# A convolution over five audio frames: the 64-row remainder of the even frames, high and low halves in one product of 128 rows

## The edit

For the even frames the 64 used rows of xb are kept twice in a new tile: rows 0 to 63 hold the high half (a further ScalarE copy ahead of the one of xb_hi) and rows 64 to 127 the low half (a further VectorE subtraction ahead of the one of xb_lo). The weights of these 64 rows are put twice into w_both, by two ScalarE copies at the beginning. One product of 128 rows in the second pass then stands for the fourth products of the first and of the second pass; the fourth product of the third pass reads 64 rows in place of 96. Par 0 has 11 products per batch in place of 12; par 1 stays as it was.

```diff
--- before.py
+++ after.py
@@ -38,6 +38,7 @@
 XW = P + SPAN * PB
 WPAD = D + P + SPAN * PF
 X_DMAS = 5
+HB = 2 * PB
 
 KC = HID // P
 CH = C // 2
@@ -80,6 +81,7 @@
 
         w_hi = sb("w_hi", [P, 2, SPAN + 1, C], F32R)
         w_lo = sb("w_lo", [P, 2, SPAN + 1, C], F32R)
+        w_both = sb("w_both", [P, C], F32R)
         fc1_t = sb("fc1_t", [C, HID])
         fc1_hi = sb("fc1_hi", [P, HID], F32R)
         fc1_lo = sb("fc1_lo", [P, HID], F32R)
@@ -90,6 +92,7 @@
         xa_lo = [sb(f"xa_lo{u}", [P, NPX + 1], F32R) for u in range(2)]
         xb_hi = [sb(f"xb_hi{u}", [SPAN * PB, NPE], F32R) for u in range(2)]
         xb_lo = [sb(f"xb_lo{u}", [SPAN * PB, NPE], F32R) for u in range(2)]
+        xb_both = [sb(f"xb_both{u}", [P, NPE], F32R) for u in range(2)]
         y = sb("y", [C, (B - 1) * T + TPAD])
         bn = sb("bn", [C, 2 * B + 1, 6])
         bn_part = sb("bn_part", [C, 2])
@@ -183,6 +186,7 @@
         wb_ok = sem("wb_ok")
         wt_tr = sem("wt_tr")
         w_hi_ok, w_lo_ok = sem("w_hi_ok"), sem("w_lo_ok")
+        w_both_ok = sem("w_both_ok")
         x_tr = sem("x_tr")
         x_hi_ok, x_lo_ok = sem("x_hi_ok"), sem("x_lo_ok")
         xa0_tr, xa0_hi_ok = sem("xa0_tr"), sem("xa0_hi_ok")
@@ -332,6 +336,7 @@
                 pool.memset(xa_lo[u][:, NPX:NPX + 1].bitcast(FP32), 0.0)
                 pool.memset(xb_hi[u][:, NP:NPE].bitcast(FP32), 0.0)
                 pool.memset(xb_lo[u][:, NP:NPE].bitcast(FP32), 0.0)
+                pool.memset(xb_both[u][:, NP:NPE].bitcast(FP32), 0.0)
             pool.memset(y[:, B * T:], 0.0)
             pool.memset(zt[:, :, :, NPE:], 0.0)
             pool.memset(e[:, :, T:], 1.0)
@@ -433,23 +438,31 @@
                 for par in range(2):
                     if not (isinstance(b, int) and b == 0):
                         pe.wait_ge(y_ok, 2 * b - 1 + par)
-                    k = 0
+                    k, count = 0, 3 * (SPAN + 1) - (par == 0)
                     for w, (xa, xb), ready in ((w_hi, (xa_hi, xb_hi), x_hi_ok), (w_hi, (xa_lo, xb_lo), x_lo_ok),
                                                (w_lo, (xa_hi, xb_hi), None)):
                         first = isinstance(b, int) and b == 0 and par == 0 and k == 0
                         if par == 0 and ready is not None and not first:
                             pe.wait_ge(ready, b + 1)
+                        if par == 0 and ready is None and isinstance(b, int) and b == 0:
+                            pe.wait_ge(x_hi_ok, 1)
                         if ready is None and isinstance(b, int) and b == 0:
                             pe.wait_ge(w_lo_ok, par + 1)
                         for s in range(SPAN + 1):
                             if s < SPAN:
                                 lhs, rhs = w[:, par, s, :], xa[u][:, s:s + NPE]
+                            elif par == 0 and xa is xa_lo:
+                                lhs, rhs = w_both[:, :], xb_both[u][:, :]
+                                if isinstance(b, int) and b == 0:
+                                    pe.wait_ge(w_both_ok, 2)
+                            elif par == 0 and w is w_hi:
+                                continue
+                            elif par == 0:
+                                lhs, rhs = w[0:HB, par, s, :], xb[u][0:HB, :]
                             else:
-                                if first:
-                                    pe.wait_ge(x_hi_ok, 1)
                                 lhs, rhs = w[0:SPAN * PB, par, s, :], xb[u][:, :]
                             last = nc.tensor.matmul(y_ps[:, par, 0:NPE], lhs, rhs,
-                                                    start=(k == 0), stop=(k == 3 * (SPAN + 1) - 1))
+                                                    start=(k == 0), stop=(k == count - 1))
                             k += 1
                         if first:
                             transpose_w(1)
@@ -732,6 +745,7 @@
                     if not (isinstance(b, int) and b == 1):
                         act.wait_ge(y_mm, 2 * b - 2)
                     nc.scalar.activation(xa_hi[u][:, 0:NPX], xa_ps, ACT.Copy)
+                nc.scalar.activation(xb_both[u][0:HB, 0:NP], xb_ps[0:HB, :], ACT.Copy)
                 nc.scalar.activation(xb_hi[u][:, 0:NP], xb_ps, ACT.Copy).then_inc(x_hi_ok, 1)
 
             def relu(b):
@@ -742,6 +756,10 @@
 
             weights_hi(0)
             frames_hi(0, 0)
+            act.wait_ge(w_hi_ok, 1)
+            for at in (0, HB):
+                nc.scalar.activation(w_both[at:at + HB, :], w_hi[0:HB, 0, SPAN, :].bitcast(FP32), ACT.Copy)\
+                  .then_inc(w_both_ok, 1)
             weights_hi(1)
             frames_hi(1, 1)
             act.wait_ge(bias_in, 16)
@@ -909,6 +927,8 @@
                 nc.vector.tensor_tensor(xa_lo[u][:, 0:NPX], xa_ps, xa_hi[u][:, 0:NPX].bitcast(FP32), ALU.subtract)
                 if isinstance(b, int) and b == 0:
                     dve.wait_ge(x_hi_ok, 1)
+                nc.vector.tensor_tensor(xb_both[u][HB:P, 0:NP], xb_ps[0:HB, :],
+                                        xb_hi[u][0:HB, 0:NP].bitcast(FP32), ALU.subtract)
                 nc.vector.tensor_tensor(xb_lo[u][:, 0:NP], xb_ps, xb_hi[u][:, 0:NP].bitcast(FP32), ALU.subtract)\
                   .then_inc(x_lo_ok, 1)
 
```

## The program it belongs to

```python
g = x[:, idx, :].reshape(B, L - 4, 5 * 80)      # five neighbouring frames of 80 features, B = 8, L = 750
y = relu(einsum('blk,ok->blo', g, W) + b)       # 128 channels
h = (y - mean) * rsqrt(var + EPS) * gamma + beta   # mean, var over batch and frames
h = h + attention(layernorm(h))
h = h + ffn(layernorm(h))                       # Haar bands, two linear layers with a gelu
```

## Baseline

| what | value |
|---|---|
| median time of 3 runs (lowest to highest) | 205.31 us (204.79 to 205.59) |
| profiled execution: own time, span of the trace | 205.55 us, 203.7 us |
| TensorE (PE) busy in the span | 195.0 us, 96% |
| VectorE (DVE) / ScalarE (ACT) busy | 130.1 us, 64% / 120.1 us, 59% |
| mean granted TensorE clock | 0.995 |
| chain that ended last, share of L451 (context products) | 16% |
| stretch of the context products (first to last start) | 7.3 to 45.5 us |

### Profiler output for the unedited kernel

The page is one execution under the profiler, slowest core; times in us unless marked ns, Lnnn a source line. Parts: engine busy times, 40 slices in busy tenths (PEclk is TensorE's granted clock), DMA queues, the critical chain, the costliest instruction groups (busy, mean ns, idle before and its releaser), DMA issues.

```text
span 203.7 us, 4063 instructions
## 1 busy us (share of the span) xinstructions
PE 195.0 (96%) x1354; PEld 160.3 (79%) x1354; DVE 130.1 (64%) x462; ACT 120.1 (59%) x216; POOL 42.6 (21%) x63
## 2 busy tenths in 40 slices
PE   7999999998899999799999999999999999999991
PEld 2999999994369969669869879779689699756651
DVE  1454444446726385998996797796846614569893
ACT  3453444325776673979389296394592798279530
POOL 2000000001322356263552622331110200020000
PEclk9999999999999999999999999999999999999997
DMA  5463530000000524404333134003006000004336
GB/s 145 102 171 60 117 78 14 0 0 2 2 3 0 101 53 75 84 2 80 77 72 62 24 77 79 0 0 77 2 3 77 0 2 3 0 0 150 124 124 207
DMA packets 34216, 11.46 MB, mean 56 GB/s; under 512 B 27128, under 2 KB 34136, under 8 KB 34200
## 3 DMA queue, kind: packets, MB, share of 16 engines
q1 hardware_dynamic: 33510, 10.61, 23.9%
q10 hardware_dynamic: 690, 0.65, 1.0%
HBM read 3.48 MB, written 3.06 MB: 32 GB/s over the span
## 4 chain that ended last, share of the span: by engine, by line
PE 71%; DVE 13%; POOL 5%; issue 3%; DMA 3%; ACT 3%; DVEq 1%; SPq 1%; POOLq 0%; ACTq 0%
PE bank L583 20%; PE bank L451 16%; PE bank L567 5%; PE bank L566 5%; PE bank L568 5%; PE bank L615 4%; PE bank L404 3%; PE bank L602 2%; PE bank L603 2%; DVE z L1054 2%; POOL h_halves L369 2%; PE bank L421 1%; DMA ht_halves<-h_halves 1%; DMA zt<-z_split 1%; PE bank L426 1%
## 5 line engine op out<-in xcount | busy, mean ns | idle before, releaser
L583 PE MATMUL bank<-z,e 128*128 128x129 f32 (+1 forms) x576 | 68.1, 276 | 0.0
L583 PEld LDWEIGHTS bank<-z,e 128*128 128x128 f32 (+1 forms) x576 | 66.7, 190 | 0.9
L790 ACT ACTIVATE e<-bank,shift_c 128x746 f32<-128x746 f32 x48 | 42.4, 882 | 28.7 <-PE bank L568 26.4
L566 PE MATMUL bank<-zt 128*128 128x373 f16 x94 | 30.3, 322 | 1.5 <-DMA zt<-z_split 1.4
L567 PE MATMUL bank<-zt 128*128 128x373 f16 x96 | 30.9, 322 | 0.1
L568 PE MATMUL bank<-zt 128*128 128x373 f16 x96 | 30.9, 322 | 0.0
L842 ACT ACTIVATE g<-bank,fc_bias 128x374 f32<-128x374 f32 x32 | 15.7, 574 | 10.9 <-PE bank L603 10.9
L740 ACT ACTIVATE y<-bank,bias_c 128x373 f32 (+1 forms) x16 | 9.1, 572 | 20.0 <-PE bank L451 20.0
L388 POOL TENSOR_TENSOR ln_rstd<-ln_var,minus_half 128x6 f32<-128x6 f32 x8 | 10.7, 1337 | 44.3 <-DVE ln_mean L1017 44.3
L918 DVE BATCH_NORM_STATS2 bn<-y (+1 forms) x16 | 8.8, 549 | 17.1 <-ACT y L740 17.1
L805 ACT ACTIVATE n<-h,ln_off,ln_rstd 128x128 f32<-128x128 f32 x48 | 19.3, 483 | 0.0
(11 more groups left out here) (144 smaller groups left out, 304.0 us busy)
## 6 DMA issues: line engine op xcount, KB each, us to landing
out<-r SPq DMA_DIRECT2D x7, 256.0 KB
xin<-in_x SPq DMA_DIRECT2D x8, 160.0 KB
out<-r SPq DMA_DIRECT2D x7, 117.0 KB
xin<-in_x SPq DMA_DIRECT2D x8, 74.4 KB
xin<-in_x SPq DMA_DIRECT2D x16, 32.0 KB
fc_rows<-in_L_ffn_fc_w SPq DMA_DIRECT2D x1, 256.0 KB, 3.2
out<-r ACTq DMA_DIRECT2D x1, 256.0 KB
xin<-in_x SPq DMA_DIRECT2D x8, 29.2 KB
```

Source lines behind the costliest of these rows:

```text
L566: nc.tensor.matmul(dst, w_hi_z, zt[:, par, 0, 0:NP], start=True, stop=False)
L583: last = nc.tensor.matmul(o_ps[:, par, j * (C + 1):(j + 1) * (C + 1)], e[0:rows, k, tile_cols(i):tile_cols(i) + P], z[zu][0:rows, k, :], s ...
L790: nc.scalar.activation(e[:, i, 0:T].rearrange("p (a n) -> p a n", a=2), s_bufs[i % 3 if b >= 2 else i % 2], ACT.Exp, bias=shift_c[:, :]).t ...
```

## Expected

TensorE was taken to bound the stretch where the change acts. The sum was 205.3 + 0.35 (additions less saved products) + about 1.9 (64-row product) = 207.6 us, range 205.2 to 208.6 us.

## Timing with the edit

The edit cost 1.7% of the run time.

The changed kernel takes 208.78 us (median of 6 runs, 208.09 to 209.21) against 205.05 us for the kernel before (median of 6 runs). The ratio is 1.0172 with a 95% interval of 1.0152 to 1.0192, which of 205.05 us is 3.5 us slower. The profiled execution took 208.51 us, its span is 206.7 us, and its mean granted TensorE clock is 1.0, before 0.995. The changed kernel had the higher clock, so the clock does not explain its loss.

The account below looks back on a forecast made before the run.

Parts of the forecast that it names:

- The gain from one product fewer per batch: TensorE's gapless products, 0.17 us start to start: one fewer in each of eight batches takes off 1.4 us.
- The copies at the beginning: Added ScalarE copy and VectorE subtraction: batch 2's transposes come about 1.55 us later; free in later batches.
- Additions and saved product together: Delay at the beginning, about 1.55 us, less 1.2 us for products saved in the batches after: +0.35 us.
- The 64-row product: End of third pass: array runs empty when row count changes, going in, perhaps coming out; 1.4 to 2.7 us lost.

## Looking back

### Why the prediction was right in direction and too small

**Main cause of the outcome: a product of 64 rows between products of 128 rows.** Across that change, in either direction, the weight load does not run ahead of its matmul: it starts together with it (in the changed kernel at 32.02 and 32.03 us going in, both at 32.39 us coming out), where other loads start 0.17 us earlier than their matmuls. Each pair of changes costs 0.37 to 0.39 us (seven products with the pair in them took 1.59 us in place of 1.22; with the 64-row product alone in the kernel before, a later batch took 5.18 us in place of 4.79). With eight such pairs, one per batch, that is about 3.1 us of the 3.5 us. Two runs show it from both sides: with that single product back at 96 rows the changed kernel took 205.7 us in place of 208.8, and with that single product at 64 rows the kernel before took 208.6 us in place of 205.2.

**The gain from one product fewer per batch: right.** The prediction took 0.17 us for one product, from start to start. In the changed kernel a later batch takes 40.14 - 35.14 = 5.00 us, before 4.79. With the product back at 96 rows it takes 38.39 - 33.77 = 4.62 us, so the removed product does give back 0.17 us in each later batch.

**The copies at the beginning: right, a little too small.** The prediction held that one more copy and one more subtraction per batch are free later on and lengthen the chain of the first two batches by about 1.55 us. With these additions alone the kernel took 206.9 us, 1.6 us more than before (95% interval 1.1 to 2.0), and later batches kept their 4.78 us. In the trace of that kernel the transposes of batch 2, which wait for the low half of batch 1, come 1.73 us later, and 14.69 - 12.69 = 2.00 us later in the changed kernel with its 64-row product put back to 96 rows, so this delay is known to some 0.3 us. The added subtraction takes more than the 0.5 us that the prediction gave it: in batch 1 the last subtraction starts 13.89 - 12.78 = 1.11 us after the first in the changed kernel, before 12.10 - 11.64 = 0.46 us, which is 0.65 us more. Additions and saved product together were put at +0.35 us; with the 64-row product out of the way the changed kernel took 0.2% (0.07 to 0.35%) more than before, 0.4 us.

**The 64-row product: held on both sides as supposed, but priced too low.** This is the step that failed, in its size: the prediction gave the 64-row product in each batch 1.4 to 2.7 us, took 1.9 in its sum, and 3.1 were measured. It rested on one place of the kernel before, a weight load of 64 rows held for 0.17 us behind short transposes, counted once going in and perhaps once coming out. In the products of 374 columns the hold is 0.24 us going in and 0.18 us coming out; both changes occur in every batch, and the load then starts no earlier than its matmul. The seven products around it take 1.59 us in place of 1.22, so TensorE loses 0.37 us at each pair, more than twice what the saved product gives back. Hence 208.78 us, 0.2 us above the upper end of the range, where 207.6 was forecast.

The Trainium skill's page "TensorEngine Tiling (Array Packing)", section Key Properties, says that a change of tiling mode, unlike a change of tile, drains TensorE. The traces agree with that, if a product of 64 rows among products of 128 is such a change of mode, which no record here shows: three products of 64 rows in a row cost 0.38 us extra, as much as one. The Trainium skill's page "TensorE: Matmul & The Clock Gate", section "LDWEIGHTS (loading the stationary operand)", says that a load's time goes by its columns and not by its rows. The trace agrees for the load itself, as the loads of 64 rows take about 0.18 us, those of 128 rows 0.19. The loss lies in when the load starts.

**The sum closes.** The 64-row product alone cost 3.2 us, the additions alone 1.6 us, and seven saved products of 0.17 us give back 1.2 us (that of batch 0 stands ahead of a wait for the low half, which covers it). That is 3.6 us, and 3.5 were measured.

What stays open: which row counts set this off. 64 rows do, and 96 rows did not next to 128; nothing between was tried. The prediction's reason, that the array runs empty, fits the held loads and their late starts, but no record shows it directly.

### What to carry to other kernels

In a chain of products that keeps TensorE full, look at the row count of each product's weights before saving rows: padding a product of 64 rows with zero weights to 96, in a tile that already had those rows, took 0.37 us off each pair of changes here. Where 64 rows can't be avoided, put such products next to each other, because three of them in a row cost 0.38 us extra, no more than one. A copy that is hidden in the steady state can still stand in the chain of the first batches: cost the beginning by itself.

### What was not expected of the hardware

Between products of 128 rows, fewer rows made a product dearer. With the granted clock at 1.0, one product of 374 columns and 64 rows held the next one off for 32.39 - 32.03 = 0.36 us, where one of 96 or 128 rows does so for 0.17 us. The kernel before has a place that looks alike: in each of four groups of products with 64 weight columns, from 178.15 to 187.89 us, the first load is held for 0.23 to 0.25 us by nothing that the profile shows. No run here tests that one.

```profile
181.40 0.20 PEld L615 LDWEIGHTS bank<-g,fc_t 128*64 128x64 f32 x4 [0.24 <-issue]
```
